# Tile 0's gathered experts: 12 and 14 of 33 picks beside the gates instead of 4, the rest over 29 up steps

## Chip, cores and metric
One Trainium2 chip (trn2), all 8 cores. Each core runs the same program on 512 of 4096 tokens. The metric is device time in microseconds of the slowest core.

## What is computed
Per token (512 numbers), a layer of product keys, then a state mixer, then the layer of product keys again with the same weights. This document is about the product-key layer:

```
q = layernorm(x) @ Wq                      # 4 heads, 2 halves of 64
sim1, sim2 = q1 . keys1, q2 . keys2        # 128 keys a half
s, i = top 8 of each; best 8 of the 64 sums; index = i1*128 + i2
hidden = silu(x . e_down[index]) * relu(score)     # 4 heads x 8 = 32 picks
x = x + 0.5 * sum(hidden * e_up[index])    # E = 4096; an index past it reads the last row
```

## The kernel before, in words
Each core has four tiles of 128 tokens and does the layer twice, as stage 0 and stage 1. The engines are TensorE (PE), VectorE (DVE), ScalarE (ACT), GpSimd (POOL) and the DMA queue of SyncE (SP). Every engine has its own program, written out by hand in order; an engine never passes a waiting instruction, and semaphores tie the engines together.

**Tiles 1 to 3, dense.** All 4096 experts are computed for their 384 tokens, in 32 blocks of 128. In the *down* phase PE does for step `i` 12 matmuls of 384 columns (`down`, L1008) into one of three PSUM banks; ACT takes silu of them (`silu`, L566 and L568). In the *up* phase PE does for block `u` 9 matmuls of 512 columns (`up`). An fp32 product is made of high and low parts. ACT writes the high part of a weight (`weights_high`, L510) six blocks ahead, after PE has used that slot, and DVE (L885) or POOL (L390) the low part. In stage 0's down phase POOL does the low parts; in stage 1's they come back from memory; in both up phases DVE does them. The hidden values get a high part from ACT (L587) and a low part from POOL (L397), or for every sixth block from DVE (L868).

**Gates.** What weighs the hidden values is spread into place by 12 batches of 16 one-hot matmuls, placed between down steps 8, 9, 11, 13, 15, 16, 18, 20, 22, 23, 25 and 27 (`GATES_AT`). I call batch n and what goes with it *turn* n. For it DVE writes the one-hots (`one_hots`: L815 equality, L821 values, L826 places; between them steps of the merging of scores, `merge`, by the numbers in `SHARES`), ACT places the values (`place_values`, L548, four copies), PE multiplies (L1056), ACT copies out (`gates_copy`, L538), and DVE multiplies into hidden (`gates_mult`, L877). PE's batch n waits for placing n, for one-hot n and for `gates_mult` n-2. Merging of tile 0's scores gives the indices of the gathers.

**Tile 0, picks.** It is computed by 33 picks: pick 0 is the last expert, the others are gathered, one row for each of the 128 tokens (`gather`, POOL, L411), into one of `NROW` = 5 row buffers, so that gather k waits until pick k-5 is added. For pick k DVE multiplies the down half of the row with x and sums (`project`, L839), ACT takes silu and the weight (`pick_hidden`, L555 and L558), DVE adds the weighted up half to the sum (`add`, L855). The first picks of a stage read x and the sum from SBUF (`xs0`, `acc`), those from down step 28 on from PSUM (`xs_p`, `acc_p`). Before the change turns 8 to 11 project one pick each and the next turn adds it; four more stand beside down steps 28 to 31; the other 25 stand one at each of up steps 0 to 24. DVE's turn n is in this order: the one-hots of n, `gates_mult` of n-1, the adds of turn n-1's picks, the projections of turn n's. ACT's turn n stands ahead of the silu of its down step:

```
if (n := t * NB + b) > EARLY:
    pick_hidden(s, n - EARLY - 1)
gates_copy(s, t, b)
if t * NB + b + 1 < BATCHES:
    place_values(s, t * NB + b + 1)
...
silu(s, i)
weights_high(s * ITEMS + i + NW)
```

The end: tile 0's sum goes to `xres` with the outputs of tiles 1 to 3 and from there to memory.

Of the kernel before, what the change touches and what calls it, by code (L numbers as in the profile page):

```python
# [27 lines left out]
STEPS = E // P  # L28
# [25 lines left out]
EARLY = 8  # L54
EARLY_PICKS = BATCHES - EARLY
DOWN_PICKS = EARLY_PICKS + AHEAD
GATHER_AT = GATES_AT[2]
# [13 lines left out]
def gather_step(k):  # L71
# [14 lines left out]
def build_program():  # L86
# [20 lines left out]
    with ExitStack() as ctx:  # L107
# [140 lines left out]
        SHARES = [[5, 5, 5, 5], [3, 3, 2, 2], [0] * NB]  # L248
# [121 lines left out]
        def _(pool):  # L370
# [65 lines left out]
            def gathers(s, step):  # L436
                for k in range(PICKS):
                    if gather_step(k) == step:
                        gather(s, k)
# [60 lines left out]
        def _(act):  # L500
# [103 lines left out]
            for s in range(STAGES):  # L604
                for i in range(STEPS):
                    for t, b in batches_before(i):
                        if (n := t * NB + b) > EARLY:
                            pick_hidden(s, n - EARLY - 1)
                        gates_copy(s, t, b)
                        if t * NB + b + 1 < BATCHES:  # L610
                            place_values(s, t * NB + b + 1)
                    if i == AHEAD_AT:
                        act.wait_ge(g_mult, (s + 1) * BATCHES)
                        act.copy(xs_p, xs0[:]).then_inc(xs_up, 1)
                    silu(s, i)
                    weights_high(s * ITEMS + i + NW)
                    if i + 1 == GATES_AT[0]:
                        place_values(s, 0)
                    if i >= AHEAD_AT:
                        hidden_high(s, i - AHEAD_AT)  # L620
                        pick_hidden(s, i - AHEAD_AT + EARLY_PICKS - 1)
                for v in hidden_beside(0):
                    hidden_high(s, v)
                pick_hidden(s, DOWN_PICKS - 1)
                for u in range(STEPS):
                    if u:
                        for v in hidden_beside(u):
                            hidden_high(s, v)
                    if s == 0 and u - 1 - NH + LEAD in MATRIX_AT:
                        state_matrix(MATRIX_AT.index(u - 1 - NH + LEAD))  # L630
                    if u < STEPS - TAIL and (n := s * ITEMS + STEPS + u + NW) < STAGES * ITEMS:
                        weights_high(n)
                    if DOWN_PICKS + u < PICKS:
                        pick_hidden(s, DOWN_PICKS + u)
# [35 lines left out]
        def _(dve):  # L670
# [160 lines left out]
            def project(s, k):  # L831
# [4 lines left out]
                if k == EARLY_PICKS:  # L836
                    dve.wait_ge(xs_up, s + 1)
                xs_row = xs0[:] if k < EARLY_PICKS else xs_p
# [3 lines left out]
            def add(s, k):  # L842
# [6 lines left out]
                else:  # L849
                    dve.wait_ge(added, n)  # L850
                    if k == EARLY_PICKS:
                        dve.wait_ge(hot2_done, (s + 1) * BATCHES)
                    sum_in = acc[:] if k <= EARLY_PICKS else acc_p
                    sum_out = acc[:] if k < EARLY_PICKS else acc_p
# [79 lines left out]
            for s in range(STAGES):  # L934
                for n in range(BATCHES):
# [10 lines left out]
                for k in range(AHEAD):  # L946
                    gate(s, AHEAD_AT + k - 1)
                    weights_low(s * ITEMS + AHEAD_AT + NW + k)
                    add(s, EARLY_PICKS + k - 1)
                    project(s, EARLY_PICKS + k)  # L950
                add(s, DOWN_PICKS - 1)
                gate(s, STEPS - 1)
                for u in range(STEPS):
                    if u + LEAD - 1 in DVE_HIDDEN:
                        hidden_low(s, u + LEAD - 1)
                    if DOWN_PICKS + u < PICKS:
                        project(s, DOWN_PICKS + u)
                    if u + NW < STEPS:
                        weights_low(s * ITEMS + STEPS + NW + u)
                    if 0 < u <= PICKS - DOWN_PICKS:  # L960
                        add(s, DOWN_PICKS + u - 1)
# [274 lines left out]
```

## Time and profile before

| what | us |
|---|---|
| median of 3 runs (lowest, highest) | 431.87 (430.33, 432.29) |
| the profiled execution, its own time | 427.64 |
| its span, core 1, the slowest (all cores 422.1 to 426.1) | 426.1 |
| busy: PE, DVE, ACT, POOL | 383.0, 336.6, 229.3, 233.7 |
| stage 0: PE's gate batch 0, batch 11, first up block | 56.94, 125.68, 137.97 |
| stage 1: the same | 272.46, 336.26, 348.53 |
| stage 1: end of PE's last matmul | 422.9 |

The page gives one execution as the profiler saw it, on the slowest core. A timeline row has the start, the length, the engine, the kernel's line, and in brackets how long the engine was idle ahead of it and what ended that. A group of matmuls is shown as one row while no longer idle time parts it. The mean granted TensorE clock of the cores was 0.979 to 0.984.

### The profile page before, as it was taken

How to read it: one execution, taken by the hardware profiler on the slowest of the kernel's cores; microseconds unless marked ns; L12 is line 12 of the kernel's file. 1: busy time of each engine (PE TensorE's matmuls, PEld its weight loads, DVE VectorE, ACT ScalarE, POOL GpSimd, SP SyncE). 2: the span in 40 equal slices, each digit the busy share in tenths (PEclk: the TensorE clock that was granted, in tenths of full speed). 3: DMA queues.
4: the chain of work that ended last, by engine and by line, in shares of the span. 5: the costliest groups of instructions: out<-in, count | busy, mean ns of one | idle time of the engine just before them, and what ended most of it. 6: DMA issues, size and time to landing. Idle time of an engine off the chain costs nothing.

```text
span 426.1 us, 8569 instructions; the slowest of 8 cores (422.1 to 426.1 us)
## 1 busy us (share of the span) xinstructions
PE 383.0 (90%) x2173; PEld 341.9 (80%) x2173; DVE 336.6 (79%) x843; ACT 229.3 (54%) x573; POOL 233.7 (55%) x242
## 2 busy tenths in 40 slices
PE   5898859989989899898989989799999998989886
PEld 5888859989889577676766989799999996767665
DVE  3589949974559999999877689578554598999995
ACT  3332457567665565656542314477776556565661
POOL 2775725885956888988421100003232258888972
PEclk9899969989999999999999999899999999999999
DMA  7406861773536445666550405715553443544642
GB/s 186 152 1 205 276 212 57 213 225 110 192 113 171 134 145 172 179 167 192 158 172 2 133 17 158 240 42 164 202 196 106 161 110 122 148 146 133 161 134 100
DMA packets 30065, 62.91 MB, mean 148 GB/s; under 512 B 9628, under 2 KB 10268, under 8 KB 30016
## 3 DMA queue, kind: packets, MB, share of 16 engines
q1 hardware_dynamic: 20512, 54.05, 40.4%
q0 software_dynamic: 9504, 8.30, 8.3%
q8 instruction: 19, 0.31, 0.3%
q14 instruction: 30, 0.25, 0.2%
HBM read 79.21 MB, written 9.44 MB: 208 GB/s over the span
## 4 chain that ended last, share of the span: by engine, by line
PE 33%; DVE 20%; issue 17%; ACT 10%; DMA 9%; POOL 8%; DVEq 1%; ACTq 0%; POOLq 0%; SPq 0%
PE B L1008 17%; PE O L1056 7%; DMA rows<-experts,idx 5%; DVE w L885 4%; DMA raw<-weights 4%; ACT w L510 4%; POOL hs L397 4%; PE O L1008 4%; DVE rows L839 3%; DVE B L855 3%; ACT hot L548 3%; POOL rows L411 2%; POOL w L390 1%; PE O L1143 1%; DVE i L722 1%
## 5 line engine op out<-in xcount | busy, mean ns | idle before, releaser
L1008 PE MATMUL O<-w,hs 128*128 128x512 f32 x576 | 137.4, 394 | 11.7 <-DVE hs L868 7.0
L1008 PE MATMUL B<-xT,w 128*128 128x384 f32 x768 | 140.3, 338 | 0.0
L1008 PEld LDWEIGHTS O<-w,hs 128*128 128x128 f32 x576 | 106.1, 188 | 41.8 <-issue 20.6
L1008 PEld LDWEIGHTS B<-xT,w 128*128 128x128 f32 x768 | 133.0, 189 | 0.0
L411 POOL DMA_INDIRECT rows<-experts,idx x64 | 78.0, 1219 | 60.4 <-DVE share L782 37.5
L510 ACT CAST w<-raw 128x512 fp32r<-128x512 f32 x128 | 78.4, 617 | 19.8 <-DMA raw<-weights 19.1
L390 POOL TENSOR_TENSOR w<-raw,w 128x512 fp32r<-128x512 f32 x36 | 47.4, 1326 | 45.3 <-ACT w L510 45.0
L1056 PE MATMUL O<-hot 128*128 128x128 f32 x384 | 52.0, 293 | 15.0 <-ACT hot L548 12.2
L1056 PEld LDWEIGHTS O<-hot 128*128 128x128 f32 x384 | 49.7, 207 | 18.1 <-issue 18.1
L397 POOL TENSOR_TENSOR hs<-hid,hs 128x384 fp32r<-128x384 f32 x56 | 58.5, 1049 | 9.5 <-ACT hs L587 8.3
L885 DVE TENSOR_TENSOR w<-raw,w 128x512 fp32r<-128x512 f32 x60 | 60.3, 1005 | 1.4 <-ACT w L510 1.4
L877 DVE TENSOR_TENSOR hid<-hid,O 128x288 f32<-128x288 f32 (+2 forms) x24 | 16.3, 679 | 40.7 <-ACT hid L568 28.6
L548 ACT COPY hot<-gated 32x256 f32<-32x256 f32 x96 | 38.7, 403 | 10.0 <-DVE gated L821 9.1
L855 DVE SCALAR_TENSOR_TENSOR B<-rows,hval,B 128x512 f32<-128x512 f32 x56 | 41.6, 744 | 1.7 <-ACT hval L558 1.7
L555 ACT ACTIVATE hval<-hval 128x1 f32<-128x1 f32 x66 | 13.4, 203 | 51.4 <-DVE rows L839 51.4
L839 DVE SCALAR_TENSOR_TENSOR rows<-rows,O 128x512 f32<-128x512 f32 x58 | 39.1, 674 | 1.0 <-DMA rows<-experts,idx 1.0
L448 POOL TENSOR_TENSOR hid<-hid,tmp 128x128 f32<-128x128 f32 (+1 forms) x28 | 17.5, 641 | 38.0 <-ACT hid L538 33.3
L587 ACT CAST hs<-hid 128x384 fp32r<-128x384 f32 x64 | 32.0, 503 | 0.1
L1008 PE MATMUL B<-xT,wq 128*128 128x256 f32 x192 | 25.8, 296 | 5.2 <-DVE xT L691 5.2
L1008 PEld LDWEIGHTS B<-xT,wq 128*128 128x128 f32 x192 | 24.9, 203 | 6.6 <-issue 6.6
L826 DVE TENSOR_TENSOR hot<-B,pick 128x1024 f32<-128x1024 f32 x24 | 29.0, 1208 | 0.0
L566 ACT ACTIVATE tmp<-B 128x384 f32<-128x384 f32 (+2 forms) x46 | 18.0, 392 | 18.2 <-PE B L1008 12.1
(100 smaller groups left out, 370.6 us busy)
## 6 DMA issues: line engine op xcount, KB each, us to landing
raw<-weights SPq DMA_DIRECT2D x64, 512.0 KB
lows<-w SPq DMA_DIRECT2D x16, 512.0 KB, 4.9
w<-lows SPq DMA_DIRECT2D x16, 512.0 KB, 5.4
xres<-x SPq DMA_DIRECT2D x4, 256.0 KB, 5.8
hid<-query_weights SPq DMA_DIRECT2D x2, 512.0 KB, 7.9
rows<-last_expert POOLq DMA_DIRECT2D x2, 512.0 KB
rows<-experts,idx POOLq DMA_INDIRECT x64
y<-xres SPq DMA_DIRECT2D x4, 256.0 KB, 2.0
```

The source lines that it names most:

```text
L390: pool.tensor_tensor(slot[:, L, :], raw[:, n // 2 % NR, n % 2, :], slot[:, H, :].bitcast(F32), ALU.subtract).then_inc(split_pool, 1)
L397: pool.tensor_tensor(slot[:, L, :], hid[:, u, :], slot[:, H, :].bitcast(F32), ALU.subtract).then_inc(hid_low_pool, 1)
L411: pool.indirect_dma_start(slot, None, experts_d, bass.IndirectOffsetOnAxis(ap=idx[:, k - 1:k], axis=0), bounds_check=last_expert, oob_is_e ...
L510: act.copy(w[:, n % NW, H, :], raw[:, p % NR, n % 2, :]).then_inc(w_high, 1)
L548: ins = act.copy(hot1[rows_of, n % 2, q, :, :], gated1[rows_of, n % 2, :, :])
L587: act.copy(hs[:, u % NH, H, :], hid[:, u, :]).then_inc(hid_high, 1)
L826: dve.tensor_tensor(hot2[:, n % 2, :, :], iota_p.unsqueeze(1).to_broadcast([P, GB, P]), picks[:, 1, :].unsqueeze(2).to_broadcast([P, GB, P ...
L839: dve.scalar_tensor_tensor(out=down_row, in0=down_row, scalar=1.0, in1=xs_row, op0=ALU.mult, op1=ALU.mult, accum_out=hval[:, 0, k:k + 1]). ...
L855: dve.scalar_tensor_tensor(out=sum_out, in0=up_row, scalar=hval[:, 2, k:k + 1], in1=sum_in, op0=ALU.mult, op1=ALU.add).then_inc(added, 1)
L885: dve.tensor_tensor(slot[:, L, :], raw[:, n // 2 % NR, n % 2, :], slot[:, H, :].bitcast(F32), ALU.subtract).then_inc(split_dve, 1)
L1008: ins = pe.matmul(out, lhs(a), rhs(b), start=first and k == 0, stop=last and k == 2)
L1056: ins = pe.matmul(out[:, g, :], hot2[:, n % 2, g, :], hot1[:, n % 2, :, g, :], start=True, stop=True)
```

## The change
Three tables of order are changed; no instruction's shape is. First, the picks of each turn are listed for each stage (`PICKS_IN`): stage 0 has one in turns 4 to 7 and two in turns 8 to 11 (12), stage 1 one in turns 2 to 7 and two in turns 8 to 11 (14). Four stand beside down steps 28 to 31 as before; the remaining 17 and 15 are spread over up steps 0 to 28. The gathers follow: the first five of a stage at five steps in a row from 12 (stage 0) and 9 (stage 1) on, gather k later at one step behind the turn that follows that of pick k-5. Second, ACT places the values of turn n+1 ahead of the copy of batch n, and those of batch 0 ahead of `weights_high` of step 6, not behind that of step 7. Third, beside the gates of tile 1 the 20 steps of merging (10 for tile 0, 10 for tile 2) are shared out as 5, 10, 3, 2, not 5 each.

```diff
-EARLY = 8
-EARLY_PICKS = BATCHES - EARLY
-DOWN_PICKS = EARLY_PICKS + AHEAD
-GATHER_AT = GATES_AT[2]
+PICKS_IN = ((0, 0, 0, 0, 1, 1, 1, 1, 2, 2, 2, 2), (0, 0, 1, 1, 1, 1, 1, 1, 2, 2, 2, 2))
+EARLY_PICKS = [sum(batches) for batches in PICKS_IN]
+DOWN_PICKS = [picks + AHEAD for picks in EARLY_PICKS]
+UP_SPAN = 29
...
+def picks_by_turn(s):
+
+    left = PICKS - DOWN_PICKS[s]
+    counts = list(PICKS_IN[s]) + [1] * AHEAD
+    counts += [sum(j * UP_SPAN // left == u for j in range(left)) for u in range(STEPS)]
...
+def turn_step(turn):
+
+    return GATES_AT[turn] if turn < BATCHES else AHEAD_AT + turn - BATCHES
...
+def gather_step(s, k):
 
     if k < NROW:
-        return GATHER_AT + k
-    if k - NROW + 1 < EARLY_PICKS:
-        return GATES_AT[k - NROW + 1 + EARLY] + 1
-    return AHEAD_AT + 1 + k - NROW - (EARLY_PICKS - 1)
+        first = next(turn for turn, picks in enumerate(TURNS[s]) if picks)
+        return GATES_AT[first - 2] + 1 + k
+    turn = next(turn for turn, picks in enumerate(TURNS[s]) if k - NROW in picks)
+    return turn_step(turn + 1) + 1
...
-        SHARES = [[5, 5, 5, 5], [3, 3, 2, 2], [0] * NB]
+        SHARES = [[5, 10, 3, 2], [3, 3, 2, 2], [0] * NB]
...
                     for t, b in batches_before(i):
-                        if (n := t * NB + b) > EARLY:
-                            pick_hidden(s, n - EARLY - 1)
-                        gates_copy(s, t, b)
+                        for k in picks_in(s, t * NB + b - 1):
+                            pick_hidden(s, k)
                         if t * NB + b + 1 < BATCHES:
                             place_values(s, t * NB + b + 1)
+                        gates_copy(s, t, b)
...
                     silu(s, i)
+                    if i + 2 == GATES_AT[0]:
+                        place_values(s, 0)
                     weights_high(s * ITEMS + i + NW)
-                    if i + 1 == GATES_AT[0]:
-                        place_values(s, 0)
...
-                    if n > EARLY:
-                        add(s, n - EARLY - 1)
-                    if n >= EARLY:
-                        project(s, n - EARLY)
+                    for k in picks_in(s, n - 1):
+                        add(s, k)
+                    for k in picks_in(s, n):
+                        project(s, k)
```

The first place is ACT in stage 0, turn 10 (stage 1's reads the same). `hval` is a pick's hidden value, `hot` the placing, `hid<-O` the copy of the batch, `tmp<-B` a silu, `w<-raw` the high part of a weight. Before:

```order
L555 ACTIVATE hval<-hval 128x1
L558 ACTIVATE hval<-hval,share 128x1
L538 COPY hid<-O 128x9x4x8
L548 COPY hot<-gated 32x256 x4
L566 ACTIVATE tmp<-B 128x384
L510 CAST w<-raw 128x512
L566 ACTIVATE tmp<-B 128x384
L510 CAST w<-raw 128x512
```

After (its lines stand 21 lower in the file):

```order
L576 ACTIVATE hval<-hval 128x1
L579 ACTIVATE hval<-hval,share 128x1
L576 ACTIVATE hval<-hval 128x1
L579 ACTIVATE hval<-hval,share 128x1
L569 COPY hot<-gated 32x256 x4
L559 COPY hid<-O 128x9x4x8
L587 ACTIVATE tmp<-B 128x384
L531 CAST w<-raw 128x512
L587 ACTIVATE tmp<-B 128x384
L531 CAST w<-raw 128x512
```

Two picks stand ahead of the placing instead of one, and the copy of the batch stands behind the placing.

The second place is POOL in stage 0, from down step 23 on. `w<-raw,w` is a low part of a weight, which waits for ACT's high part of the same step (the first row is item 29), `hid<-hid,tmp` a product with gates, `rows<-experts,idx` a gather. Before:

```order
L390 TENSOR_TENSOR w<-raw,w 128x512
L448 TENSOR_TENSOR hid<-hid,tmp 128x256
L390 TENSOR_TENSOR w<-raw,w 128x512
L411 DMA rows<-experts,idx 128x1024
L390 TENSOR_TENSOR w<-raw,w 128x512 x2
L411 DMA rows<-experts,idx 128x1024
L390 TENSOR_TENSOR w<-raw,w 128x512
```

After:

```order
L411 TENSOR_TENSOR w<-raw,w 128x512
L469 TENSOR_TENSOR hid<-hid,tmp 128x256
L432 DMA rows<-experts,idx 128x1024
L411 TENSOR_TENSOR w<-raw,w 128x512
L432 DMA rows<-experts,idx 128x1024 x2
L411 TENSOR_TENSOR w<-raw,w 128x512 x2
L432 DMA rows<-experts,idx 128x1024 x2
```

Before, the gather of step 24 is of pick 5, that of step 26 of pick 6, both projected beside steps 29 and 30. After, the gathers of steps 23 and 24 are of picks 8, 9 and 10, and that of step 26 begins with pick 11; picks 8 and 9 are projected in turn 10 (step 25), picks 10 and 11 in turn 11 (step 27).

## Rows read from the trace of the kernel before

**Rows 1.** Busy tenths in 40 equal slices (10.65 us each) of DVE
```profile
DVE  3589949974559999999877689578554598999995
```

**Rows 2.** Timeline of DVE (start us, us, engine line op out<-in), one up step, stage 1
```profile
398.53 1.29 DVE L885 TENSOR_TENSOR w<-raw,w 128x512 fp32r<-128x512 f32 x1
399.75 0.74 DVE L855 SCALAR_TENSOR_TENSOR B<-rows,hval,B 128x512 f32<-128x512 f32 x1
400.40 0.67 DVE L839 SCALAR_TENSOR_TENSOR rows<-rows,O 128x512 f32<-128x512 f32 x1
```

**Rows 3.** Timeline of PE, stage 1: gate batches 0, 1, 3, 11, up steps 8 and 26
```profile
272.46 3.60 PE L1056 MATMUL O<-hot 128*128 128x128 f32 x16 [2.88 <-ACT hot L548]
...
278.85 2.02 PE L1056 MATMUL O<-hot 128*128 128x128 f32 x16 [0.70 <-ACT hot L548]
...
290.82 1.95 PE L1056 MATMUL O<-hot 128*128 128x128 f32 x16
...
336.26 2.02 PE L1056 MATMUL O<-hot 128*128 128x128 f32 x16 [0.63 <-DVE hid L877]
...
367.44 10.59 PE L1008 MATMUL O<-w,hs 128*128 128x512 f32 x45 [0.77 <-DVE hs L868]
...
410.39 12.50 PE L1008 MATMUL O<-w,hs 128*128 128x512 f32 x54 [1.23 <-DVE hs L868]
```

**Rows 4.** Timeline of PE, stage 0, down phase: gate batch 0
```profile
56.94 3.75 PE L1056 MATMUL O<-hot 128*128 128x128 f32 x16 [5.10 <-ACT hot L548]
```

**Rows 5.** Timeline of PE, stage 0: gate batches 4 and 11, up steps 8 and 26
```profile
81.41 1.95 PE L1056 MATMUL O<-hot 128*128 128x128 f32 x16
...
125.68 2.02 PE L1056 MATMUL O<-hot 128*128 128x128 f32 x16 [1.83 <-DVE hid L877]
...
157.79 6.40 PE L1008 MATMUL O<-w,hs 128*128 128x512 f32 x27 [0.39 <-DVE hs L868]
...
201.19 11.16 PE L1008 MATMUL O<-w,hs 128*128 128x512 f32 x48 [1.45 <-DVE hs L868]
```

**Rows 6.** Timeline of ACT, stage 1, turns 10 and 11
```profile
329.22 0.49 ACT L566 ACTIVATE tmp<-B 128x384 f32<-128x384 f32 x1
...
331.15 0.20 ACT L555 ACTIVATE hval<-hval 128x1 f32<-128x1 f32 x1
...
331.64 0.38 ACT L538 COPY hid<-O 128x288 f32<-128x288 f32 x1
334.37 1.65 ACT L548 COPY hot<-gated 32x256 f32<-32x256 f32 x4 [2.34 <-DVE gated L821]
...
337.97 0.20 ACT L555 ACTIVATE hval<-hval 128x1 f32<-128x1 f32 x1
```

**Rows 7.** Timeline of DVE, stage 1, turn 10
```profile
331.92 0.75 DVE L855 SCALAR_TENSOR_TENSOR acc<-rows,hval,acc 128x512 f32<-128x512 f32 x1 [2.57 <-ACT hval L558]
332.59 0.68 DVE L839 SCALAR_TENSOR_TENSOR rows<-rows,xs 128x512 f32<-128x512 f32 x1
```

**Rows 8.** Timeline of DVE, stage 0, turn 10
```profile
119.84 1.15 DVE L855 SCALAR_TENSOR_TENSOR acc<-rows,hval,acc 128x512 f32<-128x512 f32 x1 [2.57 <-ACT hval L558]
120.92 1.77 DVE L839 SCALAR_TENSOR_TENSOR rows<-rows,xs 128x512 f32<-128x512 f32 x1
```

**Rows 9.** Timeline of POOL, stage 0, the same us
```profile
120.40 1.73 POOL L390 TENSOR_TENSOR w<-raw,w 128x512 fp32r<-128x512 f32 x1
```

**Rows 10.** Timeline of ACT, stage 0: silu of step 6, silu of step 21 in turn 7
```profile
50.93 0.49 ACT L568 ACTIVATE hid<-B 128x384 f32<-128x384 f32 x1
...
108.57 0.38 ACT L566 ACTIVATE tmp<-B 128x256 f32<-128x256 f32 x1 [2.25 <-POOL hid L448]
```

**Rows 11.** Costliest groups: gathers and w remainders on POOL (busy us, mean ns | idle)
```profile
L411 POOL DMA_INDIRECT rows<-experts,idx x64 | 78.0, 1219 | 60.4 <-DVE share L782 37.5
...
L390 POOL TENSOR_TENSOR w<-raw,w 128x512 fp32r<-128x512 f32 x36 | 47.4, 1326 | 45.3 <-ACT w L510 45.0
```

**Rows 12.** Chain of waits in stage 0's up phase: one gather, start us and us
```profile
163.66 3.89 DMA rows<-experts,idx
```

More of the change, by code:

```diff
@@ L68, in hidden_beside, with picks_in @@
     return [v for v in range(AHEAD if u == 0 else u + LEAD, u + LEAD + 1) if v < STEPS]
-def gather_step(k):
+def picks_by_turn(s):
+    left = PICKS - DOWN_PICKS[s]
+    counts = list(PICKS_IN[s]) + [1] * AHEAD
+    counts += [sum(j * UP_SPAN // left == u for j in range(left)) for u in range(STEPS)]
+    assert sum(counts) == PICKS
+    firsts = [sum(counts[:turn]) for turn in range(len(counts))]
+    return [list(range(first, first + count)) for first, count in zip(firsts, counts)]
+TURNS = [picks_by_turn(s) for s in range(STAGES)]
+def picks_in(s, turn):
+    return TURNS[s][turn] if turn >= 0 else []
+def turn_step(turn):
+    return GATES_AT[turn] if turn < BATCHES else AHEAD_AT + turn - BATCHES
+def gather_step(s, k):
     if k < NROW:
-        return GATHER_AT + k
-    if k - NROW + 1 < EARLY_PICKS:
-        return GATES_AT[k - NROW + 1 + EARLY] + 1
-    return AHEAD_AT + 1 + k - NROW - (EARLY_PICKS - 1)
+        first = next(turn for turn, picks in enumerate(TURNS[s]) if picks)
+        return GATES_AT[first - 2] + 1 + k
+    turn = next(turn for turn, picks in enumerate(TURNS[s]) if k - NROW in picks)
+    return turn_step(turn + 1) + 1
 def gated_first(i):
@@ L437, in gathers @@
                 for k in range(PICKS):
-                    if gather_step(k) == step:
+                    if gather_step(s, k) == step:
                         gather(s, k)
@@ L632, in _ @@
                         weights_high(n)
-                    if DOWN_PICKS + u < PICKS:
-                        pick_hidden(s, DOWN_PICKS + u)
+                    for k in picks_in(s, BATCHES + AHEAD + u):
+                        pick_hidden(s, k)
                 if s + 1 == STAGES:
@@ L948, in _ @@
                     weights_low(s * ITEMS + AHEAD_AT + NW + k)
-                    add(s, EARLY_PICKS + k - 1)
-                    project(s, EARLY_PICKS + k)
-                add(s, DOWN_PICKS - 1)
+                    for j in picks_in(s, BATCHES + k - 1):
+                        add(s, j)
+                    project(s, EARLY_PICKS[s] + k)
+                add(s, DOWN_PICKS[s] - 1)
                 gate(s, STEPS - 1)
@@ L955, in _ @@
                         hidden_low(s, u + LEAD - 1)
-                    if DOWN_PICKS + u < PICKS:
-                        project(s, DOWN_PICKS + u)
+                    for k in picks_in(s, BATCHES + AHEAD + u):
+                        project(s, k)
                     if u + NW < STEPS:
                         weights_low(s * ITEMS + STEPS + NW + u)
-                    if 0 < u <= PICKS - DOWN_PICKS:
-                        add(s, DOWN_PICKS + u - 1)
+                    for k in picks_in(s, BATCHES + AHEAD + u - 1) if u else []:
+                        add(s, k)
                 if s + 1 == STAGES:
```

15 lines of the change are left out of this document (8 added, 7 removed).

## Prediction

> **What bounds the kernel now.** I read the slices first, then DVE's and PE's timelines. In the slices DVE is at 9 tenths through both up phases and at 3 to 8 beside most gates [rows 1]: the up phases have too much for DVE, the down phases too little, and the change evens this out. An up step with a pick holds DVE for 2.48 us, from 398.53 to the next step's start: 1.22 for the low part of a weight, 0.65 for the add, 0.61 for the projection [rows 2]. PE without a wait needs 2.06 us a step: 54 matmuls, six steps, in 12.50, less 0.16 for the last one's tail [rows 3]. PE stands at block 8 until DVE brings its hidden low part [rows 3, 5], and the 24 blocks from there on take 55.5 us in stage 1 (367.44 to 422.9) and 54.6 in stage 0 (157.79 to 212.4), not 49.4.
>
> The down phases are the question. After idling, PE takes batch 0 at 272.46, with 2.88 idle ahead and 3.60 for matmuls that take 2.02 later [rows 3]; in stage 0 it is 5.10 and 3.75 [rows 4]. Then it keeps pace: batches 1 to 3 take 12.0 us for two turns, 6.0 each where two steps stand between. From turn 9 on, where the picks begin, it does not. In turn 10 ACT comes to its pick at 331.15, DVE has waited 2.57 for it, adds at 331.92 and projects at 332.59; only then come equality and values of one-hot 11, and ACT, which stood idle 2.34, places them at 334.37 and is done at 336.02. PE's batch 11 starts at 336.26, 0.63 late. ACT's next pick comes at 337.97: the round trip is 6.82 us [rows 6, 7, 3]. It is a loop of two engines: pick on ACT, add and projection and values on DVE, placing on ACT, two silus with their casts (329.22 to 331.15, 1.93 us), next pick. PE cannot pass it, since a batch waits for its placing.
>
> **The change, part by part.** *Placing 0 ahead* removes PE's idle time before batch 0 and the long batch behind it. Stage 1: 2.7 and 1.6, and the 0.70 before batch 1 [rows 3]: 5.0 us. Stage 0: ACT ends the silu of step 6 at 51.4 [rows 10], the placing takes 1.65, so batch 0 starts near 53.2, not 56.94: 3.7, and 1.7 for the shorter batch: 5.4. Bounds: nothing, if one-hot 0 is late, and the whole 5.10 + 1.7. The larger share of merging in turn 1 costs nothing: it falls where DVE idles while the second down step runs; without that cover it would be some 2.5 us once (five merging steps by the lengths of the value products, an estimate).
>
> *The loop, stage 1.* It now starts in turn 3, as the first add. With one pick and two steps it was 6.82; the copy of the batch (0.38) used to run while DVE worked [rows 6] and now stands behind the placing: 7.2. Beside tile 2 the larger copy and a merging step between equality and values add an estimated 0.5 (the copy has nearly twice the columns): 7.7; one step less takes off 0.96. A second add or projection is 0.67 [rows 7]; a second pick on ACT hides under the first add. So turns 3 to 10: 7.9, 6.75, 7.7, 7.7, 7.4, 6.9 (one step, three DVE operations), 8.5, 8.5, in sum 61.4. Batch 3 comes at 290.82 - 5.0 = 285.8, ACT's pick 1.0 behind. Batch 11 starts as its placing ends, which is a copy and two silus, 2.1 us, ahead of the next pick: 285.8 + 1.0 + 61.4 - 2.1 = 346.1. It was 336.26: **+9.8**.
>
> *The loop, stage 0.* Batch 4 was at 81.41 [rows 5], now 76.0; ACT comes some 3.2 later, as it waits for POOL there (an estimate: the like wait of turn 7 is 2.25, and the silu's step ends 1 us behind the batch's start). Turn 4 is 3.4 (no add, the projection is done early). Here one price is added. Beside POOL's low part at 120.40 [rows 9] DVE's add and projection took 1.15 and 1.77, against 0.75 and 0.68 in stage 1 [rows 8, 7]: 1.49 for one pick; both read two SBUF operands, as only early picks do. The ends are 0 and 1.49 a pick; I take 0.7 for one pick and 1.3 for two. The silu of step 21 waits 2.25 for POOL [rows 10]. So turns 5 to 9: 8.4, 8.4, 10.35, 7.9, 9.8.
>
> The Trainium skill, "SBUF — State Buffer", section "Who interferes with whom", speaks against this change: a DVE instruction with two SBUF inputs contends with a GpSimd instruction that reads SBUF, and one with a single SBUF input does not. The stretched pair agrees. By that rule read to its end, moved picks pay each time POOL works, and stage 0 would cost some 4 us more, 454.7.
>
> *The gathers.* With 5 row buffers and two picks a turn the gathers of picks 8 and 9 move to steps 23 and 24, and turn 10 is at step 25. On POOL they stand behind the low parts of items 29 and 30, whose high parts ACT writes just ahead of turn 10's pick. From that pick, at A: low part 29 and a product end at A + 1.0, gather 8 runs 1.2, low part 30 takes 1.3 [rows 11], gather 9 starts at A + 3.9 and lands 3.89 after its start [rows 12]: A + 7.8. DVE wants it at A + 4.1. So turn 10 takes 13.6, not 9.8. Ends: nothing, and 3.9 more where a landing takes twice as long. Turns 4 to 10 sum to 61.9, from 79.2 to 141.1; batch 11 starts 2.1 earlier, at 139.0, not 125.68: **+13.3**. In stage 1's down phase POOL has no low parts until step 26, so only turn 11 is hit: gather 13 stands behind item 32's and comes 2.6 late; in stage 0 gather 11 is 2.0 late. Both hold DVE, behind it the last gates, the casts of `hs` on ACT and POOL.
>
> *The up phases.* From batch 11 to block 8 PE took 31.2 and 32.1 us, bound by DVE, which runs some four steps behind. One more projection and one more add and the late gather (2.0 to 2.6), less what the missing picks of steps 2 and 4 give back, make it 3.5 and 3.0 longer. From block 8 DVE has five or six picks in ten steps, 1.8 to 1.95 us a step on average, under PE's 2.06: 24 steps go at 49.4 in stage 1 (-6.1) and, with the two small matrix steps, 50.7 in stage 0 (-3.9); 0.8 comes off at the turn of the stages, where tile 0's sum was late. Net **-2.6** and **-1.7**. Bounds of the saving: 0 and 8 each, since 32 steps at 2.06 are 66 against 74.4.
>
> **Sum:** 9.8 + 13.3 - 2.6 - 1.7 = +18.8. Against the profiled execution, 427.64, that is 446.4. The median of the runs shown is 4.2 above that execution; by the median it is 431.87 + 18.8 = 450.7.
>
> **Rivals.**
> *The idle time is really free (faster).* If ACT is never held in a turn, placings stay inside PE's 6.0 us a turn. Then the down phases only gain, 5.4 + 5.0, and the up phases some 5.5 each: 431.9 - 21.4 = 410.5. For it: DVE is at 3 to 8 tenths beside stage 1's gates, the placings go first, and ten picks at 1.34 are only 13 us. Against: the idle time lies behind the pick, which comes at the end of a step. It decides at a round trip of 6.0; one pick already took 6.82. Chance 0.09.
> *The loop alone.* It holds at one pick's length, gathers land in time, no stretched operand, DVE catches up sooner: 18.8 less 8.4 of late gathers (3.8, 2.0, 2.6) and 5.7 of stretched operations (0.7 in turns 5 to 7, 1.0, 1.3, 1.3) leaves +4.7, 436.6. Where up savings are also full, it ends within 0.5%. Chance 0.19 for it slower, 0.05 for no difference.
> *More late gathers.* Gathers of 5.8 us and POOL's adds in front make two more turns in each stage wait by 2 us: +8, 459. Chance 0.10.
> My forecast has 0.57.
>
> **Chances and range.** A measurement can tell about 0.5% (2.2 us) from no change. Slower by more: 0.57 + 0.19 + 0.10 = 0.86; within: 0.05; faster: 0.09. The range goes from 436 (the loop alone) to 460 (more late gathers); what is left out is the faster case and the tails.
>
> **What would show it.** In the profile after: batch 0 at about 53 and 270 with next to no idle ahead; batches of stage 1 from 3 on 7 to 8.5 apart, idle PE ahead of each, ended by ACT's placing; ACT's idle before the placing rising well over 2.34; DVE in stage 0, turn 10, waiting for gathers 8 and 9; batch 11 of stage 0 at about 139; batches 3 and 11 of stage 1 some 60 apart, not 45.4; then up steps at 2.06 with no wait for DVE's hidden low part behind block 8. I am wrong if batches stay 6 apart, or if DVE still fills the up phases. I am wrong in size if the gathers do not show.

## Result, and the profile of the changed kernel

The changed kernel took 472.97 us (median of 4 runs, 466.0 to 480.74) where the kernel before took 432.08 (4 runs, 430.33 to 432.8): a ratio of 1.082, 95% interval 1.076 to 1.089. Two of these four runs, and a few of the runs below, fell in a slower state, in which the cores of one die show a lower granted clock; every ratio here compares fast runs alone, and those of the changed kernel took 466.0 to 467.8 us, so that the ratio is not that of the two medians. Run again beside the first experiments (c_after), the changed kernel had 1.090 (1.083 to 1.096), 467.93 us. It is slower, as forecast, but by twice the amount, and outside the range of 436 to 460: the profiled execution took 466.0 us (span 464.4) against 427.64 (span 426.1), +38.3 in span where the working gave +18.8.

In the slices of the changed kernel (busy tenths in 40 slices, each 11.6 us) DVE is indeed no longer at 9 all through stage 1's up phase, the last seven slices [rows 1], but PE is not full there either:

```profile
PE   5889889587484989999989989996986897988986
DVE  3599984763746788999876789867557579977876
POOL 2785629658744687776321000206035068756542
PEclk9899999799697999999989999997997998999999
```

PE's timeline of the changed kernel, the places of the argument (the answers to [rows 3 to 5]):

```profile
54.70 2.02 PE L1079 MATMUL O<-hot 128*128 128x128 f32 x16 [1.96 <-ACT hot L569]
...
87.47 3.75 PE L1079 MATMUL O<-hot 128*128 128x128 f32 x16 [4.96 <-ACT hot L569]
...
122.88 3.76 PE L1079 MATMUL O<-hot 128*128 128x128 f32 x16 [7.93 <-ACT hot L569]
...
145.23 3.75 PE L1079 MATMUL O<-hot 128*128 128x128 f32 x16 [7.39 <-ACT hot L569]
...
368.56 2.02 PE L1079 MATMUL O<-hot 128*128 128x128 f32 x16 [1.72 <-ACT hot L569]
...
414.75 2.32 PE L1031 MATMUL O<-w,hs 128*128 128x512 f32 x9 [0.94 <-POOL hs L418]
417.65 6.38 PE L1031 MATMUL O<-w,hs 128*128 128x512 f32 x27 [0.58 <-DVE hs L890]
424.43 4.33 PE L1031 MATMUL O<-w,hs 128*128 128x512 f32 x18 [0.39 <-POOL hs L418]
429.73 2.29 PE L1031 MATMUL O<-w,hs 128*128 128x512 f32 x9 [0.97 <-POOL hs L418]
432.62 6.41 PE L1031 MATMUL O<-w,hs 128*128 128x512 f32 x27 [0.61 <-DVE hs L890]
```

These are batches 0, 5, 9 and 11 of stage 0, batch 11 of stage 1, and a piece of stage 1's up phase, in which PE stops several times every six steps. Between marks on PE's timeline the 38.3 us divide so (the forecast's parts beside them):

| part | before | changed | difference | forecast |
|---|---|---|---|---|
| start to batch 11, stage 0 | 125.68 | 145.23 | +19.6 | +13.3 |
| batch 11 to stage 1's first down step | 127.1 | 128.3 | +1.2 | -1.7 |
| first down step to batch 11, stage 1 | 83.5 | 95.0 | +11.5 | +9.8 |
| batch 11 to the end of the up blocks | 86.6 | 92.3 | +5.7 | -2.6 |
| the rest | 3.2 | 3.6 | +0.3 | 0 |

Two parts carry most of the miss of 19.5: 6.3 us in stage 0's down phase and 8.3 in stage 1's up phase. Stage 0's up phase with the turn of the stages adds 2.9, stage 1's down phase 1.7.

**Stage 0, turn 4.** DVE's rows, and POOL's row that issues the load of `last_expert`:

```profile
82.94 1.48 DVE L861 SCALAR_TENSOR_TENSOR rows<-rows,xs 128x512 f32<-128x512 f32 x1 [5.74 <-DMA rows<-last_expert]
```
```profile
75.73 0.78 POOL L429 DMA_DIRECT2D rows<-last_expert  x1
```

The load for pick 0 is issued at down step 12 (before: 11), but is wanted at turn 4 now, not 8. DVE can start on it 7.2 us after its issue, where the gather of [rows 12] took 3.9. DVE stands 5.74 in front of one-hot 5 (4.4 to 5.7 on the eight cores), and PE 4.96 in front of batch 5.

**Stage 0, turn 10**, as forecast: DVE waits 4.24 for gather 8, then ACT has stood 8.70 before it can place one-hot 11.

```profile
140.58 0.69 DVE L861 SCALAR_TENSOR_TENSOR rows<-rows,xs 128x512 f32<-128x512 f32 x1 [4.24 <-DMA rows<-experts,idx]
```
```profile
143.34 1.64 ACT L569 COPY hot<-gated 32x256 f32<-32x256 f32 x4 [8.70 <-DVE gated L843]
```

**Stage 1, up phase.** DVE and POOL over two steps, where a step with a pick and one without alternate:

```profile
420.41 0.74 DVE L877 SCALAR_TENSOR_TENSOR B<-rows,hval,B 128x512 f32<-128x512 f32 x1
...
421.68 0.68 DVE L907 TENSOR_TENSOR w<-raw,w 128x512 fp32r<-128x512 f32 x1
421.99 1.24 POOL L432 DMA_INDIRECT rows<-experts,idx  x1 [2.06 <-DVE B L877]
423.26 1.98 POOL L418 TENSOR_TENSOR hs<-hid,hs 128x384 fp32r<-128x384 f32 x2
423.47 2.33 DVE L907 TENSOR_TENSOR w<-raw,w 128x512 fp32r<-128x512 f32 x1 [1.11 <-ACT w L531]
...
425.73 0.74 DVE L877 SCALAR_TENSOR_TENSOR B<-rows,hval,B 128x512 f32<-128x512 f32 x1
```

POOL comes to its gather and idles 2.06 for DVE's add (the last 0.84 of it lie behind the add's end); then it runs two low parts of `hs` in a row, 423.26 to 425.24; DVE's low part of a weight, 0.68 when POOL is at no low part, begins beside them and ends at 425.80, 0.56 behind POOL's; only then comes the next add. The ring is 5.32 us for these two steps, where PE needs 4.1; over the last 24 blocks the mean is 4.8 for two. In the kernel before, POOL has no such wait from block 8 of stage 1 on; here it has eight, 16.5 us.

### The profile page after: what moved, and what is told of

It is laid out like the page before. It is cut to its first block, busy times and chain, and to the rows that moved or that the text cites. A ratio compares the mean times of both kernels' runs of the same rounds, so it can differ in the third digit from the quotient of the medians.

```text
span 464.4 us, 8569 instructions; the slowest of 8 cores (460.1 to 464.4 us)
## 1 busy us (share of the span) xinstructions
PE 393.7 (85%) x2173; PEld 351.1 (76%) x2173; DVE 345.2 (74%) x843; ACT 226.0 (49%) x573; POOL 230.4 (50%) x242
## 4 chain that ended last, share of the span: by engine, by line
PE 24%; issue 22%; ACT 19%; DVE 17%; DMA 10%; POOL 4%; ACTq 1%; DVEq 1%; POOLq 0%; SPq 0%
PE B L1031 14%; ACT w L531 8%; DVE rows L861 6%; DMA raw<-weights 5%; PE O L1079 4%; DVE B L877 3%; PE O L1031 3%; DMA rows<-experts,idx 3%; ACT hot L569 3%; POOL w L411 2%; ACT hs L608 2%; DMA hid<-query_weights 2%; ACT tmp L587 2%; ACT hval L576 1%; ACT hval L579 1%
## 5 line engine op out<-in xcount | busy, mean ns | idle before, releaser
L1031 PE MATMUL O<-w,hs 128*128 128x512 f32 x576 | 138.4, 398 | 13.3 <-POOL hs L418 10.1
L1031 PE MATMUL B<-xT,w 128*128 128x384 f32 x768 | 144.3, 344 | 0.6 <-ACT tmp L587 0.5
L1031 PEld LDWEIGHTS O<-w,hs 128*128 128x128 f32 x576 | 107.9, 190 | 42.4 <-issue 20.3
L1031 PEld LDWEIGHTS B<-xT,w 128*128 128x128 f32 x768 | 136.2, 194 | 1.5 <-issue 1.4
L432 POOL DMA_INDIRECT rows<-experts,idx x64 | 74.7, 1167 | 85.4 <-DVE s L771 37.5
L1079 PE MATMUL O<-hot 128*128 128x128 f32 x384 | 56.5, 309 | 39.2 <-ACT hot L569 35.0
L1079 PEld LDWEIGHTS O<-hot 128*128 128x128 f32 x384 | 53.4, 221 | 43.3 <-issue 43.3
L907 DVE TENSOR_TENSOR w<-raw,w 128x512 fp32r<-128x512 f32 x60 | 69.0, 1150 | 15.9 <-ACT w L531 15.9
L576 ACT ACTIVATE hval<-hval 128x1 f32<-128x1 f32 x66 | 13.3, 202 | 61.2 <-DVE rows L861 61.2
L877 DVE SCALAR_TENSOR_TENSOR acc<-rows,hval,acc 128x512 f32<-128x512 f32 x24 | 20.9, 871 | 25.7 <-ACT hval L579 24.8
L899 DVE TENSOR_TENSOR hid<-hid,O 128x288 f32<-128x288 f32 (+2 forms) x24 | 16.5, 687 | 22.3 <-ACT hid L559 17.9
L861 DVE SCALAR_TENSOR_TENSOR rows<-rows,xs 128x512 f32<-128x512 f32 x26 | 20.9, 817 | 15.7 <-DMA rows<-experts,idx 9.9
L877 DVE SCALAR_TENSOR_TENSOR B<-rows,hval,B 128x512 f32<-128x512 f32 x38 | 28.3, 745 | 3.9 <-ACT hval L579 3.9
```

Of the source, the lines that this page charges most:

```text
L432: pool.indirect_dma_start(slot, None, experts_d, bass.IndirectOffsetOnAxis(ap=idx[:, k - 1:k], axis=0), bounds_check=last_expert, oob_is_e ...
L861: dve.scalar_tensor_tensor(out=down_row, in0=down_row, scalar=1.0, in1=xs_row, op0=ALU.mult, op1=ALU.mult, accum_out=hval[:, 0, k:k + 1]). ...
L877: dve.scalar_tensor_tensor(out=sum_out, in0=up_row, scalar=hval[:, 2, k:k + 1], in1=sum_in, op0=ALU.mult, op1=ALU.add).then_inc(added, 1)
L907: dve.tensor_tensor(slot[:, L, :], raw[:, n // 2 % NR, n % 2, :], slot[:, H, :].bitcast(F32), ALU.subtract).then_inc(split_dve, 1)
L1031: ins = pe.matmul(out, lhs(a), rhs(b), start=first and k == 0, stop=last and k == 2)
L1079: ins = pe.matmul(out[:, g, :], hot2[:, n % 2, g, :], hot1[:, n % 2, :, g, :], start=True, stop=True)
```

## Experiments

Ratios are to the kernel before on the same chip, with 95% intervals. The first eight rows are from one chip, e8 to e11 from a second, e12 to e15 from a third; the kernel before took 429.3, 429.0 and 433.1 us there, so times in us are compared with care from one group to another. Batches, turns and blocks are counted as in the prediction.

| run | us | ratio |
|---|---|---|
| e1_placing0_ahead | 421.11 | 0.979 (0.974 to 0.984) |
| e2_first_load_early | 464.48 | 1.082 (1.077 to 1.088) |
| e3_up_each_step | 460.54 | 1.072 (1.067 to 1.077) |
| e5_gathers_later | 461.06 | 1.074 (1.069 to 1.080) |
| c_after | 467.93 | 1.090 (1.083 to 1.096) |
| e4_four_early | 430.13 | 1.002 (0.999 to 1.005) |
| e6_one_a_turn | 449.50 | 1.048 (1.042 to 1.054) |
| e7_loop_open | 428.41 | 0.997 (0.994 to 1.001) |
| e8_act_late | 426.75 | 0.993 (0.988 to 0.999) |
| e9_candidate | 421.98 | 0.983 (0.976 to 0.990) |
| e10_pe_kept_busy | 466.06 | 1.084 (1.076 to 1.091) |
| e11_stage1_early | 422.14 | 0.984 (0.975 to 0.993) |
| e12_span25 | 420.46 | 0.969 (0.958 to 0.979) |
| e13_span23 | 420.24 | 0.971 (0.963 to 0.980) |
| e14_two_mends | 456.81 | 1.054 (1.046 to 1.063) |
| e15_before_act_late | 442.06 | 1.019 (1.007 to 1.032) |

### The start gain

```diff
# the kernel before
+                    if i + 2 == GATES_AT[0]:
+                        place_values(s, 0)
                     weights_high(s * ITEMS + i + NW)
-                    if i + 1 == GATES_AT[0]:
-                        place_values(s, 0)
```

> The kernel before with one part of the change alone: placing 0 ahead of the last cast before the first gates. My theory: PE's idle time ahead of batch 0 goes in both stages and the batch lasts 2.0 instead of 3.6 to 3.8, some 5 us a stage, nothing gives it back, and the run takes 422 (ratio 0.977). Rival: the picks of turns 8 to 11 or DVE's up phase bound the end anyway, and PE only waits later: 430 to 432 (ratio 1.00).

Measured 0.979, 9 us. Batch 11 of stage 0 starts at 121.68 (before 125.68), and stage 1's first down step to its batch 11 takes 79.2 (83.5). In the mean of the eight cores the two gains are 5.6 and 3.9, against terms of 5.4 and 5.0. On six cores nothing gives them back; on two, the profiled one among them, batch 11 of stage 0 to stage 1's first down step is some 3 us longer (129.4 and 130.1, before 125.2 to 127.1), which was not taken apart. This line of the change alone is worth 2%.

### The first load

```diff
 def gather_step(s, k):
+    if k == 0:
+        return GATES_AT[0]
     if k < NROW:
```

> The changed kernel, with the load for pick 0 (last_expert, 512 KB, on POOL's queue) issued at down step 8 instead of 12 (9 in stage 1). My theory: DVE's wait of 5.74 us at pick 0 of stage 0 goes, and with it some 5.5 us of the run: batch 11 of stage 0 starts at about 139.5 instead of 145.23, the run takes 467 against 473 (ratio to the kernel before 1.068 to 1.070 against 1.082). Rival 1: the transfer is slow wherever it stands, since POOL has its low parts and the weights' loads beside it, or DVE's merging is late next: under 1 us. Rival 2, the clock: an idle stretch less lets PE keep its clock, and more than 7 us go.

DVE's wait is gone and batch 5 starts at 82.40 instead of 87.47, but batch 11 at 141.22, not 139.5: about 1 us comes back in turns 5 and 6, where PE now idles 2.06 ahead of batch 6 and takes 3.29 for it. Of the 4.0 us by which batch 11 is earlier, 0.6 are there at batch 4 already. The run was 464.48 against c_after's 467.93, 3.4 us less and not 5.5 (the intervals of the two ratios just overlap). The load is a cause, worth 3 to 4 us.

### The hold in stage 1's up phase

e3: picks in consecutive steps.

```diff
-    counts += [sum(j * UP_SPAN // left == u for j in range(left)) for u in range(STEPS)]
+    counts += [1] * left + [0] * (STEPS - left)
```

> The changed kernel, with the picks of the up phase one in each of the first 17 (stage 0) and 15 (stage 1) steps instead of spread over 29. Theory A, a hold of three engines (DVE's add, POOL's gather that waits for it, POOL's two low parts in a row that stretch DVE's low part) bounds stage 1's up phase: there block 8 to the end takes 51 to 53 instead of 58.0, while stage 0, which had no such hold, gets some 2 to 3 us longer (14 picked steps at 2.48 us, then 2.06): the run takes 467 to 471. Theory B, DVE's work is what bounds it: picks in a row make block 8 to the end in stage 1 the same 58 or longer, stage 0 longer: 475 to 478.

e5: the gathers of the up phase one step later.

```diff
-    return turn_step(turn + 1) + 1
+    return turn_step(turn + 1) + (2 if turn >= BATCHES + AHEAD else 1)
```

> The changed kernel, with each gather of the up phase one step later on POOL, behind one low part more, so that POOL does not wait for DVE's add of the same step. Rows are still there four picks, some seven steps, ahead. Theory A, the hold of DVE, POOL and the late gather is what bounds stage 1's up phase: POOL's 16.5 us of waits for DVE's adds go, block 8 to the end takes 50 to 52 instead of 58.0, stage 0 stays within 1 us, the run takes 465 to 467 (ratio 1.065 to 1.07 against 1.082). Theory B, DVE's work or its low part beside POOL bounds it, and POOL's wait is idle time that costs nothing: within 1 us of the changed kernel. Theory C, the low clock after the idle down phases: no difference either.

In e5 POOL's waits for adds of the up steps are gone. The waits of the changed kernel, then of e5, in stage 1's up phase (us in total, times, longest):

```profile
POOL rows L432 <- DVE B L877: 16.5, 8, 2.1
...
PE O L1031 <- POOL hs L418: 7.5, 7, 3.4
```
```profile
POOL hs L418 <- ACT hs L608: 16.2, 14, 1.9
...
PE O L1031 <- POOL hs L418: 3.8, 2, 3.4
```

and PE ran 264 matmuls, more than 29 blocks, without a stop:

```profile
388.24 62.51 PE L1031 MATMUL O<-w,hs 128*128 128x512 f32 x264 [3.36 <-POOL hs L418]
451.23 3.68 PE L1031 MATMUL O<-w,hs 128*128 128x512 f32 x15 [0.48 <-POOL hs L418]
```

Batch 11 to the end took 84.8, not 92.3: 7.4 of the 8.3 missed. DVE had the same operations, so theory B falls; they were shorter, 1.01 us on average for the 30 of L907 in this phase where the changed kernel has 1.20. Stage 0 did not stay within 1 us: batch 11 to stage 1's first down step took 129.9 in the mean of the cores, where the changed kernel has 128.0. e3 went the same way, stage 1 from 92.3 to 88.0. In its stage 0 the blocks were 1.1 longer, not 2 to 3, but PE's wait of 2.3 for tile 0's sum behind them was gone, so the whole was 2 us shorter. Theory A stands.

### Is it the number of picks, their doubling, or the loop?

> The changed kernel as it is, on the same chip as the three beside it, as their measure: 463 to 468, ratio 1.075 to 1.09. By both theories the same.

e4: the early picks as before.

```diff
-PICKS_IN = ((0, 0, 0, 0, 1, 1, 1, 1, 2, 2, 2, 2), (0, 0, 1, 1, 1, 1, 1, 1, 2, 2, 2, 2))
+PICKS_IN = ((0,) * 8 + (1,) * 4,) * 2
```

> The changed kernel with the early picks as they were (one in each of turns 8 to 11), all the rest of the change kept: placing 0 and the others ahead, the merging shares, 25 picks over 29 up steps. My theory: the down phases keep the start gain and lose nothing, the up phases are as long as before, since DVE has the same work: 420 to 424 (ratio 0.975 to 0.985), as with placing 0 alone. Rival: the spread over 29 steps or the merging steps in turn 1 cost by themselves, 428 to 435 (ratio 1.00 or more).

430.13: my expectation missed by 8 us, and the rival's range (428 to 435) was hit. Stage 1's down phase is within a tenth of e1's (79.1). Stage 0 has PE idle 6.45 ahead of batch 9, since the change's rule issues the load two turns ahead of its first pick, and DVE waited 8.20 for it:

```profile
109.69 0.93 DVE L861 SCALAR_TENSOR_TENSOR rows<-rows,xs 128x512 f32<-128x512 f32 x1 [8.20 <-DMA rows<-last_expert]
```

It had been issued at 101.10. So the rule costs wherever the first pick stands. The rival's two causes show as well: batch 2 waits 1.48 behind the merging steps, and with 25 picks over 29 steps PE idles 4.2 (mean of the cores) for tile 0's sum at the turn of the stages, before 0.6. How the 8 us divide among the three was not taken apart. Beyond them the moved picks themselves cost the rest, 1.090 against 1.002.

e6: one pick a turn, `PICKS_IN = ((0,) * 4 + (1,) * 8, (0,) * 2 + (1,) * 10)`, with the late gathers of e5. e7: the same table, and the loop opened; the gathers move with the adds, since a row is free one turn later:

```diff
 # ACT, ahead of the step of a batch
-                        for k in picks_in(s, t * NB + b - 1):
-                            pick_hidden(s, k)
                         if t * NB + b + 1 < BATCHES:
                             place_values(s, t * NB + b + 1)
                         gates_copy(s, t, b)
+                        for k in picks_in(s, t * NB + b - 1):
+                            pick_hidden(s, k)
 # DVE, in turn n
-                    for k in picks_in(s, n - 1):
+                    for k in picks_in(s, n - 2):
                         add(s, k)
 # gather_step
-    return turn_step(turn + 1) + 1
+    return turn_step(turn + 2) + (turn >= BATCHES + AHEAD)
```

> The changed kernel with one pick a turn from turn 4 (stage 0) and 2 (stage 1) on, none doubled: 8 and 10 early picks; gathers of the up phase one step later. Theory A, the loop of ACT and DVE at the gates: turns with a pick still take 6.8 to 8.3 us instead of 6.0, so stage 1's batches 3 to 11 are 54 to 57 apart (before 45.4, changed 62.1) and the wait for late gathers in turn 10 of stage 0 goes; the run takes 445 to 452 (ratio 1.04 to 1.055). Theory B, only the doubled picks and their late gathers hold PE, a single pick fits a turn: batches 3 to 11 are 46 to 48 apart and the run takes 415 to 425 (ratio below 0.99).

> As e6_one_a_turn, with the loop opened: ACT's pick stands behind the placing and the copy of the batch, and DVE adds each pick one turn later, so that one-hot n+1 no longer waits for a pick of the same turn. Theory A: PE's turns go back to 6.0 us, stage 1's batches 3 to 11 are 45.4 to 47 apart, both up phases run at some 2.1 us a step: 410 to 418 (ratio 0.955 to 0.975). Theory B, DVE's and ACT's amount of work at the gates or DVE's stretched operations bound the turns, whatever the order: batches 3 to 11 stay over 52 apart, ratio over 1.02. Theory C, the low clock behind idle stretches is a cause of its own: half of the way at best.

With single picks the loop still holds PE: batches 3 to 11 of stage 1 are 59.5 apart in e6 (a little over what I expected), 46.4 in e7, 45.4 in the kernel before. PE's rows of batches 3 and 11, e6, then e7:

```profile
295.85 1.95 PE L1079 MATMUL O<-hot 128*128 128x128 f32 x16
...
355.38 2.02 PE L1079 MATMUL O<-hot 128*128 128x128 f32 x16 [0.22 <-ACT hot L569]
```
```profile
288.68 1.95 PE L1081 MATMUL O<-hot 128*128 128x128 f32 x16
...
335.05 1.95 PE L1081 MATMUL O<-hot 128*128 128x128 f32 x16
```

The same picks in the same turns, 21 us apart in the run: **the cost was the order, not the work.** That settles theory A against B for the down phases. But e7 stayed at 0.997 where I expected 0.955 to 0.975. PE idles 5.08 ahead of batch 5 (the late load), stage 1's up steps take 2.34 us from block 8 on, and there is this, in DVE's and POOL's rows of stage 0:

```profile
105.19 5.84 DVE L877 SCALAR_TENSOR_TENSOR acc<-rows,hval,acc 128x512 f32<-128x512 f32 x1
```
```profile
105.21 2.51 POOL L411 TENSOR_TENSOR w<-raw,w 128x512 fp32r<-128x512 f32 x2
107.69 2.79 POOL L469 TENSOR_TENSOR hid<-hid,tmp 128x256 f32<-128x256 f32 x4
```

An add of 0.75 us lasts 5.84: it ends 0.55 behind POOL's run of six. One-hot 9 is late, and PE idles 3.82. That is the slowest core; on the other seven the same add took 1.42 to 1.66, the idle time was about 1 us, and POOL's instructions were the ones that got longer (2.97 for the same two low parts on core 4). In e8, whose down phases are the same, three of the eight cores had the long add (5.83 to 5.85) and 4.0 to 4.1 of idle PE.

### Does the lower clock cost by itself?

The changed kernel's mean granted clock is 0.947, before's 0.980, and batches behind a long idle stretch last 3.75 instead of 2.0. The edit, with no wait left out:

```diff
# PE, ahead of the matmuls of a batch: g_mult first, then
+                for _ in range({(0, 5): 16, (0, 9): 24, (0, 11): 24, (1, 5): 16, (1, 9): 16}.get((s, t * NB + b), 0)):
+                    pe.matmul(out[:, 0, :], ident[:], ident[:], start=True, stop=True)
                 pe.wait_ge(hot2_done, n + 1)
                 pe.wait_ge(placed, n + 1)
```

> The changed kernel with 16 to 24 small matmuls of the identity (128x128, their result is overwritten) ahead of the five batches that PE idles for longest: 5, 9 and 11 of stage 0, 5 and 9 of stage 1. They are there to be run in the idle time, so that PE does not come out of it at the lower clock. Theory C, the lower clock behind idle stretches is a cause of its own: the five batches last 2.0 instead of 3.75, and 5 to 9 us go, ratio 1.07. Theory A, the loop of ACT and DVE sets the pace and the longer batch is only part of its slack: the five batches last 2.0 but the next ones start hardly earlier, at most 3 us go, ratio 1.08 to 1.09.

The clock rose (0.970 to 0.981 on all cores), batch 5 lasted 2.58 and 2.0 in the two stages, and the time did not move: 466.06 against c_after's 467.93, ratios 1.084 and 1.090 with overlapping intervals. Batch 9 of stage 0 still lasted 3.63, since 2.60 of idle time were left. PE's rows there:

```profile
115.21 5.52 PE L1077 MATMUL O<-ident 128*128 128x128 f32 x48
123.33 3.63 PE L1081 MATMUL O<-hot 128*128 128x128 f32 x16 [2.60 <-ACT hot L569]
```

It starts at 123.33, where c_after has 123.11. (The row of 48 has two matmul records for each of the 24.) With four of the five batches at or near full length again, stage 1's first down step to batch 11 took 93.5 where c_after has 94.8. So the lower clock is in the main a consequence here; what goes with it is some 2 us, which the intervals do not tell from nothing.

### Towards a version that beats both

e8 is e7 with ACT's pick of an up step behind the next step's casts:

```diff
-                    for k in picks_in(s, BATCHES + AHEAD + u):
+                    for k in picks_in(s, BATCHES + AHEAD + u - 1) if u else []:
                         pick_hidden(s, k)
```

> e7_loop_open with one more reorder, in the up phases alone: ACT's pick of step u stands one step later, behind the next cast of hs and of a weight, so that ACT never waits there for DVE's projection. Theory A, in the up phases DVE's low part of a weight is held until POOL's run of low parts ends, and POOL's parts come in pairs because ACT's casts are late behind its pick: ACT's wait for the projection (12.3 us in a stretch of 35) goes, low parts of 1.9 and 2.8 us become 1.1 to 1.3, each up phase gets 2 to 4 us shorter: ratio 0.98 to 0.99. Theory B, DVE's amount of work sets the up phase: within 1 us of e7_loop_open (0.997).

In stage 1 it does what was expected: batch 11 to the end takes 80.8 instead of 85.3, and ACT's waits for projections in it fall from 27.8 us to 7.7. In stage 0 the same edit gives most of it back, 129.9 from batch 11 to stage 1's first down step against 126.5: the blocks are no shorter (71.2 in the mean of the cores, 70.2 in e7), and behind them PE idles 5.72 for tile 0's sum (3.55 in e7). In all 0.993, not the 0.98 to 0.99 expected.

e9 is e8 with the first load at step 7, the merging shares [5, 5, 5, 5] in tile 0 of stage 0, and `PICKS_IN = ((0,0,0,0,1,1,0,1,0,1,1,1), (0,) + (1,) * 11)`; e11 has the same, but stage 0's `(0,) * 8 + (1,) * 4`, and its first load at step 11 (9 in stage 1).

> A version meant to beat both kernels: e8_act_late, the first load at step 7, the old merging shares in tile 0 of stage 0, stage 0 with 6 early picks and none in turns 6 and 8 (so that no add or projection stands beside POOL's run of butterflies and products, where e7_loop_open had an add of 5.84 us), stage 1 with 11 early picks from turn 1 on. Theory A (that hold and the late load are what is left in stage 0's down phase): batch 9 of stage 0 has under 1 us of idle PE ahead of it instead of 3.82, batch 5 under 1 us instead of 5.08, batch 11 at 121 to 123; ratio 0.96 to 0.97. Theory B, the hold of 5.84 is not POOL's doing: batch 9 stays late by 3 us or more, ratio 0.975 to 0.99.

> As e9_candidate, but with early picks moved in stage 1 alone (11 there), stage 0 with its 4 in turns 8 to 11 as in the kernel before. If early picks in stage 0 still cost beside POOL's work, this is the faster of the two: ratio 0.955 to 0.965 against 0.965; if POOL's holds are avoided by skipping turns 6 and 8, e9_candidate is 1 to 3 us faster. An add stands beside POOL's work in turns 9 to 11 in both.

Both missed the range hoped for (0.983, 0.984), and cannot be told apart; e9's ratio is in theory B's range, but its batch 9 is late by less than theory B's 3 us. No long add is left, and batch 9 of e9 still has 2.15 idle ahead on the slowest core (0.50 on three others): ACT's silu waits 2.28 for POOL's products, as it waits 2.25 in the kernel before [rows 10]. Of the 3.82 the hold was thus less than half. The greater part of the miss is behind stage 0's up blocks, where PE idles 4.6 to 8.1 on the eight cores. PE's row in e9, then in e12, where stage 0's up picks are spread over 25 steps instead of 29 (e13: 23):

```profile
213.55 1.09 PE L1139 MATMUL B<-ident,xs 128*128 128x128 f32 x4 [8.06 <-DVE xs L709]
```
```profile
211.40 0.60 PE L1139 MATMUL B<-ident,xs 128*128 128x128 f32 x4
```

> e9_candidate with the picks of stage 0's up phase over 25 steps instead of 29. In e9_candidate, e8_act_late and e11_stage1_early PE ran the up blocks of stage 0 at 2.06 us and then idled 5.7 to 7.9 us at the turn of the stages, where tile 0's sum was late. Theory A: the last picks of a spread over 29 steps make that sum late; over 25 steps the idle time falls under 2.5 us, ratio 0.97 to 0.975. Theory B, DVE is simply behind with its work by then: the idle time only moves into the up blocks, ratio as e9_candidate, 0.983.

> As e12_span25, with 23 steps, one pick in each. Theory A: the sum is still earlier, the blocks perhaps 1 to 2 us longer: within 1.5 us of e12_span25. Theory B: as e9_candidate.

The idle time is gone on all eight cores, but only part of it is gained. In their mean, e9 against e12: 6.9 us of idle time go, the blocks take 74.8 instead of 70.6, and what follows up to stage 1's first down step takes 38.8 instead of 40.8 (PE came out of the idle stretch at a granted clock of 0.50, and the same four matmuls lasted 1.09 instead of 0.60); batch 11 to that step takes 126.7, not 130.5. So theory B is partly right too, and of the fall in the ratio, 0.983 to 0.969, a part is the slower kernel before on the third chip: the times are 421.98 and 420.46 and the intervals overlap. **e12 at 0.969 (0.958 to 0.979) is faster than both kernels**; e13 is the same within the interval. Against placing 0 alone (0.979) it is not surely faster.

e14 puts both mends of the changed kernel together: the load at step 8, and later gathers in stage 1's up phase only.

> The changed kernel with the two causes mended that my forecast did not have: the first load at down step 8, and the gathers of stage 1's up phase one step later. If they are independent and account for their parts, 4 + 7 us go: 456 to 459 on this chip, ratio 1.062 to 1.07. Rival: the same idle time, counted twice: ratio 1.074 or more, as with the late gathers alone.

456.81, 11.1 us under c_after, on another chip; the ratio, 1.054, is below the range expected. The marks in the traces say the same: in the mean of the cores batch 11 of stage 0 comes at 141.4 (changed kernel 144.2), and batch 11 of stage 1 to the end takes 84.3 on the slowest core (92.3). The two causes add up.

e15: the kernel before, with placing 0 ahead and ACT's pick late.

> The kernel before with placing 0 ahead (as e1_placing0_ahead) and ACT's pick of an up step behind the next step's casts. Theory A, the order on ACT is what makes POOL's low parts bunch and hold DVE, in the kernel before too: both up phases get 2 to 5 us shorter than in e1, ratio 0.96 to 0.97. Theory B, with 25 picks in a row DVE's amount of work is the bound (43.0 us busy of 43.0): ratio as e1, 0.979.

1.019: my theory fell. With a pick in every step the late pick does harm: from batch 11 of stage 1 to the end of the up blocks 94.6 us on core 1 (granted clock 0.972), where e1 took 86.6, and PE waits up to 2.88 at a time for DVE's hidden low part. Four of the eight cores ran at a granted clock of 0.91, and are not used here; the four others took 431 to 436 us, against 413 to 420 for all eight in e1. What DVE lacks there was not taken apart; POOL's waits for adds are in its rows (five, 9.7 us, up to 2.1).

## Why the prediction was right in direction and wrong in size

- *Placing 0 ahead*, 5.4 + 5.0: right (batch 1 of stage 1 starts 21.0 us behind the first down step, before 26.1; batch 1 of stage 0 at 58.69, before 63.48); alone 9 us.
- *More merging in turn 1 costs nothing*: wrong by 1.6. Batch 2 waits 1.58 for its placing; with the old shares (e9) it does not.
- *The loop*, the chief reason: right. Stage 1's batches 3 to 11 are 62.1 apart, forecast 60.3; in stage 0 ACT's picks of turns 5 to 10 are 8.33, 8.60, 9.83, 8.52, 9.48 and 13.70 apart, forecast 8.4, 8.4, 10.35, 7.9, 9.8 and 13.6. e7 shows that it is a loop. From ACT's first pick on, then, stage 0 went as forecast to 0.1 us; what was missed lies ahead of it.
- **The step that failed in the down phases** was "Turn 4 is 3.4 (no add, the projection is done early)". The projection waited 5.74 for a load whose issue I had not followed. ACT's first pick was forecast for 79.2 + 3.4 = 82.6 and came at 88.8, and batch 11 at 145.2 instead of 139.0. Of these 6.2 us 2.5 were there at batch 4 (78.5, forecast 76.0: the merging, and 0.6 less from placing 0); the other 3.7 are the load's, and e2 gives 3.4 of them back.
- *The gathers*: right. DVE's wait was 4.24 where 3.8 was the term, in turn 11 2.78 and 2.64, forecast 2.6 and 2.0.
- **The step that failed in the up phases** was "From block 8 DVE has five or six picks in ten steps, ... under PE's 2.06: 24 steps go at 49.4 in stage 1". They took 58.0, although DVE did have idle time (10.3 us of waits for ACT's casts). I had costed DVE's load and left out what the thinner table does to POOL: its gather now waits for an add of the same step, its low parts bunch, and each bunch holds DVE's next low part. In stage 0, with 17 picks not in strict alternation, block 8 to the end took 51.4, forecast 50.7; and batch 11 to block 8 took 34.6 and 34.3, forecast 35.1 and 34.7.
- *The turn of the stages*, -0.8: it was +1.9, of which 1.4 are PE's wait for tile 0's sum (2.29, before 0.90), since the spread brings the last picks close to the end. e9 against e12 shows the same mechanism at its largest.
- *Stretched operations*: the ends of 0 and 1.49 a pick were too narrow, as 5.84 in e7 shows. On the changed kernel's slowest core no early add or projection took over 1.75.

The Trainium skill ("SBUF — State Buffer", "Who interferes with whom") has a DVE instruction with two SBUF inputs contend with a GpSimd instruction that reads SBUF. The traces agree, and give the size: the value product, with one input from PSUM, keeps its 0.42 beside a low part of POOL, L907 goes from 0.68 to 2.33, the add from 0.75 to as much as 5.84.

## What to carry to other kernels

Idle time of an engine at a place where two engines hand work back and forth is no room for more work: draw the loop first, and move the hand-over out of it (e6 to e7, 5% of the run) before filling it. When a table that spaces operations is changed, follow every issue it moves, the first load and the queue behind each wait above all, and ask at both ends of a phase what now comes last. A load average that fits does not mean that the phase runs at the faster engine's pace.

## What the runs showed of the hardware

A DVE instruction with both operands in SBUF need not be slowed in proportion beside POOL: it can be held until POOL's run of instructions is over (it ended 0.56 us behind POOL's run of 1.98, 0.55 behind one of 5.3). On the other seven cores the same add ended some 0.55 us behind POOL's first instruction of that run, in 1.42 to 1.66, and POOL's next ones took longer instead; there it had begun 0.2 to 0.4 us inside the run. The four held adds (one in e7, three in e8) had begun within 0.02 us of the run's start. That alone does not decide, since the low part of a weight at 423.47 had begun 0.21 inside its run of two and was held for both; what does was not taken apart. The plain 512 KB load from POOL's queue took 7.2 us from issue to the reader's start, and 8.6 in e4; a gather of the same tile size 3.9 [rows 12]. And PE's mean granted clock rose from 0.94 to 0.975 with filler matmuls (e10) without a gain in time that the intervals show, while in e9 PE came out of 8.06 us of idle time at 0.50, the lower of its two levels, and four small matmuls took 1.09 us, not 0.60 as in e12 at 1.00.
